# Operands of the first two heads written straight from PSUM, and the start-up work in another order

### What is the reference?

```python
xn = layernorm(x)
# attention: 16 heads of rank 64 for each of the 4 batches
xq = einsum('btd,hrd->bthr', xn, Q)
xk = einsum('bud,hrd->buhr', xn, K)
attn = softmax(einsum('bthr,buhr->bthu', xq, xk) / sqrt(128), axis=3)
a = einsum('bthu,bud,hde->bte', attn, xn, VO)
# experts: each token goes to its best one, if that has room
gates = softmax(tokens @ wg); expert_idx = argmax(gates)
h = relu(dispatched @ w1 + b1); y = h @ w2 + b2
out = x + a + gate * y[token]
```

### What was edited?

Heads 0 and 1 get weights of their own: each head's 64 rows of `Q` and of `K` are loaded twice, into both halves of the partitions (`qk_twice`), transposed and split (`w_twice`). Their four projections land in four PSUM banks with queries or keys in all 128 partitions; ScalarE and VectorE write `q_hh`, `k_1h`, `k_hl` and `q_ml` from there. The projections of heads 2 and 3 are both made in the step before the first one; heads 4 on keep their place. In a projection's semaphore counts two are now subtracted. The statistics of batches 1 to 3 stand together behind the split of the first tokens, the weights' transposes 0 and 1 behind the first projections, the transposes and splits 2 and 3 behind the routing logits; the VO loads are issued by ScalarE behind the first operands, the second square root behind those loads, and the high part of batch 0's tokens (`xa`) behind ScalarE's normalising. GpSimd's own program is as it was.

The diff, without the declarations of the semaphores:

```diff
@@ -104,6 +104,9 @@
+        qk_twice = probs[0][:, 0:4 * D].rearrange("p (c d) -> p c d", c=4)
+        w_twice = [p_lo[1][:, i, :] for i in range(2)]
@@ -145,12 +148,13 @@
-        WT = [OUT[1], OUT[0], M[0], M[1]]
+        WT = [OUT[1], OUT[0], OUT[1], OUT[0]]
+        first_bank = [SCbank[1], SCbank[2], SCbank[3], SCbank[0]]
...
-            return SCbank[s.n + 1] if isinstance(s.n, int) and s.n < 3 else OUT[1][:, :]
+            return OUT[0] if isinstance(s.n, int) and s.n == 3 else OUT[1]
@@ -263,10 +272,8 @@
-            for k in range(-4, -1):
-                one(0, k)
+            one(0, -1)
             yield "scales"
-            one(0, -1)
             yield "tokens"
@@ -296,6 +303,13 @@
+        def made_in(quad, k):
+            a4 = Step(quad, k + 4)
+            if isinstance(quad, int) and quad == 0 and k == -1:
+                return [Step(0, 2), a4]
+            return [a4] if a4.real() else []
@@ -321,16 +335,15 @@
-                if b == 0:
-                    sp.dma_start(qk_raw[:, 0, :, :], Q.rearrange("(g two) r d -> (two r) g d", two=2)).then_inc(qk_raw_in, 16)
-                    sp.dma_start(qk_raw[:, 1, :, :], K.rearrange("(g two) r d -> (two r) g d", two=2)).then_inc(qk_raw_in, 16)
+            sp.dma_start(qk_raw[:, 0, :, :], Q.rearrange("(g two) r d -> (two r) g d", two=2)).then_inc(qk_raw_in, 16)
+            sp.dma_start(qk_raw[:, 1, :, :], K.rearrange("(g two) r d -> (two r) g d", two=2)).then_inc(qk_raw_in, 16)
...
-                    sp.wait_ge(proj_made, s.n - 1)
+                    sp.wait_ge(proj_made, s.n - 3)
@@ -368,34 +381,19 @@
-                    if k == -4:
-                        q, keys = Step(0, 0), Step(0, 1)
-                        sp.wait_ge(hi_ok, 1)
-                        lay_out_queries(q, 0, q)
-                        sp.wait_ge(lo_ok, 2)
-                        lay_out_keys(q, 0, keys)
-                        lay_out_low_queries(q, 0, q)
-                        lay_out_keys_again(q, 0, keys)
-                        lay_out_queries(keys, 1, q)
-                        lay_out_keys(keys, 1, keys)
-                        lay_out_low_queries(keys, 1, q)
-                        lay_out_keys_again(keys, 1, keys)
-                    elif k == -3:
-                        pass
-                    elif k % 2 == 0:
-                        sp.wait_ge(lo_ok, a4.n + 1)
+                    if k % 2 == 0:
+                        sp.wait_ge(lo_ok, a4.n - 1)
                         lay_out_queries(a4, 0, a4)
...
                         lay_out_low_queries(a4, 1, a3)
-                        sp.wait_ge(lo_ok, a4.n + 1)
+                        sp.wait_ge(lo_ok, a4.n - 1)
                         lay_out_keys(a3, 0, a4)
...
                     else:
-                        sp.wait_ge(lo_ok, a4.n + 1)
+                        sp.wait_ge(lo_ok, a4.n - 1)
                         lay_out_keys(a3, 0, a4)
@@ -439,7 +437,8 @@
-            for k in range(-4, 2):
+            lay_out_shift(Step(0, 0))
+            for k in range(-2, 2):
@@ -656,14 +655,33 @@
+            for part, rows_ in ((0, slice(0, R)), (0, slice(R, P)), (1, slice(0, R)), (1, slice(R, P))):
+                act.dma_start(qk_twice[rows_, part:4:2, :], (Q, K)[part][0:2, :, :].rearrange("h r d -> r h d")).then_inc(twice_in, 16)
             root(0, 0, NT)
+            act.wait_ge(twice_made, 1)
+            act.activation(w_twice[0], M[0], ACT.Copy).then_inc(twice_hi_ok, 1)
+            high_tokens(0)
+            for h in range(2):
+                q, keys = first_bank[2 * h], first_bank[2 * h + 1]
+                act.wait_ge(first_made, 2 * h + 1)
+                act.activation(q_hh[h][:, :], q, ACT.Copy).then_inc(q_hh_in[h], 32)
+                act.wait_ge(first_made, 2 * h + 2)
+                if h == 0:
+                    act.wait_ge(pad_ok, 9)
+                act.activation(k_1h[h][R:P, :], keys[R:P, :], ACT.Copy).then_inc(k_1h_in[h], 16)
+                act.activation(k_hl[h][0:R, :], keys[0:R, :], ACT.Copy).then_inc(k_hl_in[h], 16)
             act.dma_start(VOp[:, :, 0:D], VO.rearrange("h d e -> d h e")).then_inc(vo_in, 16)
             act.dma_start(vo0[:, :, :], VO[:, 0:1, :].rearrange("h o e -> o h e").to_broadcast([D, H, D])).then_inc(vo_in, 16)
+            root(1, NT, TILES)
             w_high(0)
             w_high(1)
-            high_tokens(0)
-            act.activation(xa[:, 0, 0, :, :], xn[:, 0:NT, :], ACT.Copy).then_inc(xa_hi_ok, 1)
+            act.wait_ge(wg_in, 16)
+            act.activation(wg_r[:, 0, :], wg_sb[:, :], ACT.Copy).then_inc(wg_hi_ok, 1)
+            act.wait_ge(scale_ok, 1)
+            for t in range(NT, TILES - NT):
+                act.activation(xn[:, t, :], acc[:, t // NT, t % NT, :], ACT.Identity,
+                               bias=ln[:, 2, t:t + 1], scale=ln[:, 3, t:t + 1]).then_inc(xn_rest_ok, 1)
+            act.activation(unused[:, :], ln[:, 0, 0:1], ACT.Exp)
@@ -711,33 +729,25 @@
                     high_part(1)
-                if isinstance(s1.n, int) and 0 <= s1.n < 4:
+                if isinstance(s1.n, int) and 1 <= s1.n < 4:
                     act.wait_ge(row_ok, s1.n + 1)
...
                                   shift_rows[0:P:32, :]).then_inc(shift_in[s1.par], 16)
-                if a4.real():
-                    act.wait_ge(proj_made, a4.n + 1)
+                for made in made_in(quad, k):
+                    act.wait_ge(proj_made, made.n - 1)
                     laid_out(act, quad, k, *([(k_hl_in, 32), (k_1h_in, 16)] if k % 2 else [(q_hh_in, 32)]))
-                    act.activation(hi_part(a4), proj_bank(a4)[:, :], ACT.Copy).then_inc(hi_ok, 1)
+                    act.activation(hi_part(made), proj_bank(made)[:, :], ACT.Copy).then_inc(hi_ok, 1)
...
                 if part == "scales":
-                    w_high(2)
-                    w_high(3)
-                    act.wait_ge(wg_in, 16)
-                    act.activation(wg_r[:, 0, :], wg_sb[:, :], ACT.Copy).then_inc(wg_hi_ok, 1)
-                    root(1, NT, TILES)
-                    act.activation(unused[:, :], ln[:, 0, 0:1], ACT.Exp)
-                    act.wait_ge(scale_ok, 1)
-                    for t in range(NT, TILES - NT):
-                        act.activation(xn[:, t, :], acc[:, t // NT, t % NT, :], ACT.Identity,
-                                       bias=ln[:, 2, t:t + 1], scale=ln[:, 3, t:t + 1]).then_inc(xn_rest_ok, 1)
+                    act.activation(xa[:, 0, 0, :, :], xn[:, 0:NT, :], ACT.Copy).then_inc(xa_hi_ok, 1)
                 elif part == "tokens":
...
+                    w_high(2)
+                    w_high(3)
                     act.wait_ge(xn_last_ok, NT)
@@ -814,17 +824,36 @@
+            def first_low(h):
+                q, keys = first_bank[2 * h], first_bank[2 * h + 1]
+                dve.wait_ge(q_hh_in[h], 32)
+                if h == 0:
+                    dve.wait_ge(pad_ok, 9)
+                dve.tensor_tensor(from_blocked(q_ml[h][R:P, :]), from_natural(q[R:P, :]), from_natural(q_hh[h][R:P, :].bitcast(fp32)),
+                                  ALU.subtract).then_inc(q_ml_in[h], 16)
+                dve.wait_ge(k_1h_in[h], 16)
+                dve.tensor_tensor(k_hl[h][R:P, :], keys[R:P, :], k_1h[h][R:P, :].bitcast(fp32), ALU.subtract).then_inc(k_hl_in[h], 16)
             link(statistics(0))
...
             normalise(0, NT)
-            statistics(1)
+            dve.wait_ge(twice_hi_ok, 1)
+            dve.tensor_tensor(w_twice[1], M[0], w_twice[0].bitcast(fp32), ALU.subtract).then_inc(twice_ok, 1)
+            low_tokens(0)
+            for b in range(1, B):
+                last = statistics(b)
+            link(last)
+            first_low(0)
+            moments(NT, TILES)
+            first_low(1)
+            link(scales(1, NT, TILES))
+            dve.scalar_tensor_tensor(ln[:, 2, NT:TILES], meanvar[:, NT:TILES, 0], -1.0, ln[:, 3, NT:TILES],
+                                     ALU.mult, ALU.mult).then_inc(scale_ok, 1)
             w_low(0)
             w_low(1)
-            low_tokens(0)
-            for b in range(2, B):
-                last = statistics(b)
-            link(last)
+            dve.wait_ge(wg_hi_ok, 1)
+            dve.tensor_tensor(wg_r[:, 1, :], wg_sb[:, :], wg_r[:, 0, :].bitcast(fp32), ALU.subtract).then_inc(wg_ok, 1)
@@ -878,11 +907,11 @@
-                if a4.real():
-                    dve.wait_ge(hi_ok, a4.n + 1)
+                for a in made_in(quad, k):
+                    dve.wait_ge(hi_ok, a.n - 1)
...
-                    made, hi, lo = proj_bank(a4)[:, :], hi_part(a4).bitcast(fp32), lo_part(a4)
-                    if k % 2 == 0:
+                    made, hi, lo = proj_bank(a)[:, :], hi_part(a).bitcast(fp32), lo_part(a)
+                    if a.slot % 2 == 0:
@@ -890,17 +919,7 @@
             for part in steps(dve, one):
-                if part == "scales":
-                    moments(NT, TILES)
-                    w_low(2)
-                    w_low(3)
```

(74 more changed lines are left out.)

### What does the profiler show before the change?

One profiled execution on the slowest core, in us unless ns is written; L12 is line 12 of the kernel. 1 busy time (PEld: TensorE's weight loads), 2 busy tenths in 40 slices (PEclk: granted clock), 3 DMA queues, 4 the chain that ended last, 5 costly groups with the idle time before them and its releaser, 6 DMA issues.

```text
span 549.4 us, 10539 instructions
## 1 busy us (share of the span) xinstructions
PE 521.5 (95%) x2633; PEld 433.8 (79%) x2633; DVE 465.3 (85%) x829; ACT 398.1 (72%) x682; POOL 93.8 (17%) x116
## 2 busy tenths in 40 slices
PE   3479999989999999999999999999999999999996
PEld 3367888868988888888888878888888878888884
DVE  5687989976647999999999998999999999999983
ACT  2576878862215888888888878888888878888885
POOL 6254870005214744000000020000000100000000
PEclk9698999999999999999999999999999999999999
DMA  9985875553545665555555555555555655555510
GB/s 247 212 239 146 223 173 129 125 125 107 155 129 136 174 179 134 134 134 124 129 129 132 123 151 125 130 134 129 125 124 130 171 123 125 125 130 134 115 55 23
DMA packets 62116, 76.71 MB, mean 140 GB/s; under 512 B 9152, under 2 KB 34512, under 8 KB 62096
## 3 DMA queue, kind: packets, MB, share of 16 engines
q1 hardware_dynamic: 56240, 67.79, 52.4%
q0 software_dynamic: 2176, 6.05, 3.6%
q10 hardware_dynamic: 3680, 2.63, 2.0%
HBM read 11.29 MB, written 4.72 MB: 29 GB/s over the span
## 4 chain that ended last, share of the span: by engine, by line
PE 87%; DVE 4%; ACT 3%; issue 2%; DMA 2%; SPq 1%; ACTq 1%; DVEq 0%
PE M L1027 10%; PE SC L1040 10%; PE OUT L1056 10%; PE OUT L1055 10%; PE OUT L1054 10%; PE SC L1041 10%; PE OUT L1082 9%; PE OUT L1106 2%; PE OUT L1105 2%; PE OUT L1107 2%; PE OUT L1171 2%; PE M L1171 2%; DVE negmax L840 1%; PE SC L1160 1%; DMA k_hl<-lo_made 1%
## 5 line engine op out<-in xcount | busy, mean ns | idle before, releaser
L686 ACT ACTIVATE probs<-SC 128x1024 f32<-128x1024 f32 x128 | 133.6, 1043 | 71.1 <-PE SC L1041 71.1
L848 DVE TENSOR_TENSOR p_lo<-probs,p_hi 128x1024 fp32r<-128x1024 f32 x128 | 156.7, 1225 | 26.2 <-ACT p_hi L695 25.9
L840 DVE TENSOR_REDUCE negmax<-M 128x1 f32<-128x512 f32 x256 | 164.2, 683 | 6.3 <-PE M L1027 2.6
L695 ACT ACTIVATE p_hi<-SC 128x1024 fp32r<-128x1024 f32 x128 | 134.7, 1052 | 0.1
L1040 PE MATMUL SC<-q_hh,k_hl 128*128 128x512 f32 x256 | 101.8, 398 | 1.8 <-DMA q_ml<-shift_rows 1.8
L1041 PE MATMUL SC<-q_ml,k_1h 128*128 128x512 f32 x256 | 101.0, 395 | 0.0
L1056 PE MATMUL OUT<-p_lo,xa_cur 128*128 128x512 f32 x252 | 100.5, 399 | 0.0
L1055 PE MATMUL OUT<-p_hi,xa_cur 128*128 128x512 f32 x252 | 100.4, 398 | 0.0
L1054 PE MATMUL OUT<-p_hi,xa_cur 128*128 128x512 f32 x252 | 100.3, 398 | 0.0
L1027 PE MATMUL M<-k_hl,q_hh 128*128 128x512 f32 x256 | 88.4, 424 | 10.1 <-DMA k_hl<-lo_made 6.7
L679 ACT ACTIVATE y_sb<-OUT,rden 128x128 f32<-128x128 f32 x256 | 80.6, 378 | 3.5 <-DVE rden L855 3.5
(11 more groups left out here) (168 smaller groups left out, 532.4 us busy)
## 6 DMA issues: line engine op xcount, KB each, us to landing
q_hh<-hi_made SPq DMA_DIRECT2D x124, 128.0 KB, 2.3
k_hl<-hi_made SPq DMA_DIRECT2D x62, 128.0 KB
k_hl<-lo_made SPq DMA_DIRECT2D x62, 128.0 KB
q_ml<-lo_made SPq DMA_DIRECT2D x62, 128.0 KB, 2.4
k_1h<-hi_made SPq DMA_DIRECT2D x62, 128.0 KB, 2.3
w_cur<-W SPq DMA_DIRECT2D x60, 128.0 KB
w_cur<-in_L_ffn_w SPq DMA_DIRECT2D x14, 256.0 KB, 2.9
xa_cur<-xa POOLq DMA_DIRECT2D x8, 256.0 KB, 3.3
```

The source lines that it names most:

```text
L686: act.activation(probs[half][:, :], SC[half][:, :], ACT.Exp, scale=SCALE)
L695: act.activation(p_hi[s.par][:, half * 2:half * 2 + 2, :].rearrange("p n t -> p (n t)"), SC[half][:, :], ACT.Exp, scale=SCALE).then_inc(p_ ...
L840: dve.tensor_reduce(negmax[:, j * 32:j * 32 + 1], M[j % 2], AX.X, ALU.max, negate=True).then_inc(max_ok, 1)
L848: dve.tensor_tensor(lo, probs[half][:, :], hi.bitcast(fp32), ALU.subtract).then_inc(p_lo_ok, 1)
```

### How fast was the old version?

| | |
|---|---|
| time, median of 3 runs | 550.92 us (550.62 to 551.41) |
| profiled execution: its own time / its span | 551.19 us / 549.4 us |
| granted TensorE clock, mean over the span | 0.986 |
| busy share: PE, DVE, ACT, POOL | 95%, 85%, 72%, 17% |
| PE busy in 0 to 10, 10 to 20, 20 to 30 us | 2.08, 4.34, 7.37 us |
| PE busy in 30 to 40, 40 to 50, 50 to 60 us | 7.83, 9.24, 10.00 us |
| PE busy in 60 to 100 and 100 to 540 us | 40.00 and 436.38 us |
| chain that ended last, shares of the span | PE 87%, DVE 4%, ACT 3%, DMA 2%, issue 2% |

### Faster or slower?

Run time went up by 1.4%.

| | before | changed |
|---|---|---|
| first comparison, median | 550.87 us (550.62 to 551.41, 4 executions) | 559.19 us (555.90 to 559.65, 4 executions) |
| second comparison, median | 552.11 us (549.31 to 554.03, 14 executions) | 556.38 us (555.93 to 559.40, 5 executions) |
| ratio, first comparison | | 1.0137 (1.0097 to 1.0177) |
| ratio, second comparison | | 1.0091 (1.0055 to 1.0127) |
| profiled execution: its own time / its span | 551.19 / 549.4 us | 559.65 / 557.8 us |

The change makes the kernel slower, by about 1%. The changed kernel's executions differ by up to 3.8 us among themselves, so differences of a microsecond are better read from the traces than from the medians.

What follows compares the result with a forecast made beforehand. The prediction took the start-up chain ahead of TensorE's gapless stretch from about 50 us to set the time: 550.9 + 0.7 for later tokens + 1.3 for weight splits, about 552.9 us. It predicted 552.5 us, between 547.8 and 555.5 us.

Steps and rivals of the forecast that it cites:

- the longer order behind the scales: Start-up after the second scales: table load and token high copy precede GpSimd's subtraction and four tiles, previously run beside ScalarE's.
- the 0.7 us for the later tokens: End of the start-up chain: tokens complete at about 31.3 us against 30.6 us, adding 0.7 us.
- The removed layout wait of 5.44 us: Before the first maxima product: its layout DMA wait from 16.74 us goes, so it can start near 15 us.
- The square root of the second scales: On ScalarE, behind six operand copies and both VO issues: runs at about 18.3 us instead of 19.22 us.
- Both VO issues: On ScalarE ahead of the square root: 3.2 us allowed for both, as less traffic competes by then.
- Six operand copies: On ScalarE ahead of the VO issues: 0.6 us each, from about 11.4 to 15 us.
- eight tiles, 3.17 us: Normalising behind the second scales, which take 1.6 us: eight normalised tiles take 3.17 us.
- the table load and the high copy, 2.1 us: Behind the eight tiles: 2.1 us, and only then GpSimd's subtraction, 1.5 us, and its four tiles, 3.15 us.
- The weight splits: On VectorE, moved from 17.75 us to behind the routing chain, right ahead of head 2's maxima: 1.3 us more.
- The other side: Start-up: VO issues under 2 us, weight splits in VectorE's waiting time, about 548 us; 0.29 for faster by over 0.2%.
- From about 50 us on TensorE is busy without a gap: After start-up: TensorE has no gap, so only what moves the start of that stretch moves the time.

### Why the forecast had the direction right and the size wrong

The forecast was 552.5 us (547.8 to 555.5), slower by 0.3%, with a chance of 0.48 for slower. Measured were 559.19 us against 550.87 us, and 556.38 us against 552.11 us in a second comparison. The direction came out for the reason given, the longer order behind the scales. The size failed: of the sum 550.9 + 0.7 + 1.3, the 0.7 us for the later tokens was the term that was too small, with 5.2 us measured in the first profiled execution and 3.9 us in the second.

**The main cause** is that the new start-up order completes the normalised, transposed tokens 5.2 us later, at 35.79 us instead of 30.60 us, and the routing and the steps that keep TensorE busy stand behind them. 4.0 us of that lie between the second set of layer norm scales, for batches 1 to 3 (ready at 20.72 us before, at 21.92 us after), and the tokens. With the high copy of batch 0's tokens (`xa`) made by ScalarE ahead of its wait for the scales, this stretch took 2.0 us less and the kernel 554.0 us; with the transposes also freed of their wait for the low part of head 3, it took 9.44 us against 9.88 us before the change. Only the first of these steps is seen in the time: the second kernel took 554.29 us. In its profile the tokens were complete 0.6 us earlier than in the first kernel's, but TensorE's next projection waited for the DMA of its weights, and the routing was decided 0.2 us later. The second cause is TensorE's clock. The first twelve projection matmuls ran 0.43 us apart, as they do where the granted clock is at its lower level of 1.2 GHz; before the change the first projections ran 0.23 us apart, behind 20 transposes, of which the new order leaves 8. With filler transposes ahead of them they ran 0.23 us apart again, at 2.4 GHz, the scales came 1.7 to 2.6 us earlier than in the two profiled executions of the changed kernel, and the kernel took 555.08 us, which by itself is not clear of noise. With `xa` early, the filler, and two weight splits moved later, it took 552.36 us, a ratio of 1.0013 (0.9986 to 1.0041) to the kernel before. That is how much of the loss these three give back together; the share of each in the time is not separated.

Step by step:

- *The removed layout wait of 5.44 us doesn't reach the end, as VectorE is held by the second scales.* Right. The first maxima product started at 18.32 us instead of 22.27 us, and VectorE read it at 23.23 us, 0.16 us later than before, behind the scales and two weight splits of 1.29 us together.
- *The square root of the second scales runs at about 18.3 us.* Wrong: 20.42 us. Both VO issues took 2.55 us (0.78 and 1.77), less than the 3.2 us allowed. Six operand copies were put at 11.4 to 15 us, and ran from 13.85 to 18.89 us. A part of that was put too early at any clock: with the filler work they ran from 12.70 to 16.31 us. The rest is the clock, which the forecast left out: they waited for matmuls 0.43 us apart. TensorE had idled until 8.69 us and done only eight transposes since. With the filler work the square root ran at 17.80 us.
- *Behind the scales come eight tiles, 3.17 us, then the table load and the high copy, 2.1 us; the tokens follow 11.4 us behind the scales.* This is the step that failed most: 13.87 us, 2.5 us too little, against 2.0 us by which the scales themselves were put too early. The copy stands behind the whole step in which heads 2 and 3 are projected. ScalarE made it at 28.45 us, right behind the high part of head 3, while the forecast had it start at 18.3 + 1.6 + 3.17 + 1.5 = 24.6 us. 2.0 us of these 3.9 us come from the later scales, and nearly all the rest from the projections in between and the two copies made of them. GpSimd's subtraction and four tiles followed, to 33.9 us. The Trainium skill says in "PSUM — Partial Sum Buffer", section "Engine vs sequencer instructions", that the queues of ScalarE, VectorE and GpSimd are strictly first in, first out; this trace agrees, with GpSimd idle for 20.73 us in front of a subtraction whose four following tiles had their scales at 21.92 us. The rule was known. The place of the copy in ScalarE's order was read wrongly.
- *The tokens are complete 0.7 us later.* Wrong: 5.2 us, and 3.9 us in the second profiled execution.
- *The weight splits add 1.3 us behind the routing.* They took 1.28 us and stood on the chain of waits, as said. Their net price is open. From the routing to the places of the tokens the changed kernel took 1.2 us more than the 8.58 us of the kernel before. But of the other kernels with the splits still there two took 8.59 and 8.69 us and one 9.77 us, with their half-clock stretches at different times. With them moved behind the maxima of head 2 the kernel took 555.97 us, a ratio of 1.0073 (1.0043 to 1.0103), which overlaps the changed kernel's 1.0091 (1.0055 to 1.0127).
- *The other side: the square root near 16 us, and 548 us.* No run came there. The earliest square root was at 17.80 us, with the filler work.
- *From about 50 us on TensorE is busy without a gap, so the time moves only by what moves the start of that stretch.* Not quite. TensorE idled for 1.82 us near 115 us before the change and for 1.96 us near 122 us after it, and the sum had no term for the clock there or anywhere. Behind the places the first profiled execution lost 1.5 us more; it had one stretch at half clock near 124 us, worth at most 1.7 us by estimate, that the second did not have. The range, 547.8 to 555.5 us, was too narrow for a kernel whose nine executions lie between 555.90 and 559.65 us.

Not settled: why the first comparison gave 1.0137 and the second 1.0091. The intervals overlap, and the half-clock stretches of the two profiled executions may account for a part.

### What carries over to other kernels?

When instructions are moved in one engine's order, walk that engine's new order to the instruction that another engine waits for, with everything that lies between; here one copy of 0.6 us, placed behind a step, held GpSimd's untouched program and with it every token. A wait that is taken away is worth only the distance to the next thing that its reader waits for, here 0. The same goes for a repair: where one more wait was taken away and the tokens were complete 0.6 us earlier, the next projection waited for a DMA, and the time did not fall. And where a new order takes work away ahead of TensorE's first long stretch, here 12 of 20 transposes, that stretch should also be priced at the lower clock level, matmul by matmul.

### What did the runs show of the hardware?

- The clock of the same program differs between executions. In the changed kernel all twelve first projection matmuls ran 0.43 us apart, the spacing of 1.2 GHz, in one execution, and only the first eight in another. The granted clock in the records was 1.00 for that stretch all the same, so there the spacing tells more than the clock row. The Trainium skill says in "TensorE: Matmul & The Clock Gate", section "What's actually happening", that the number of matmuls at the low clock varies from run to run; the traces agree, with seven, eight and eleven intervals of 0.42 us or more between the first projection matmuls of kernels with the same code up to there. The second scales were ready at 20.33 us in the first of these and at 22.17 us in one of the last; 0.55 us of that is the later start of the first transposes, at 8.36 and 8.91 us.
- Transposes that compute nothing raised the clock for the work behind them: with 24 and 8 of them in TensorE's pauses the projections ran 0.23 us apart instead of 0.43 us, in both profiled kernels that had them.
- The clock can fall behind a short pause in work that is otherwise full. In the changed kernel TensorE idled for 1.96 us up to 123.17 us, and the granted clock was 0.50 from 124 to 126 us; in the kernel before it idled for 1.82 us up to 115.72 us, and the granted clock stayed at 1.00. With the high copy made early, the clock fell to 0.50 behind a pause of only 1.79 us, so the length of the pause alone does not tell the cases apart.
- The price of a DMA issue is not fixed. The same broadcast VO load held ScalarE for 3.10 us in the kernel before, with the DMA engines' busy share at 1.16 meanwhile, and for 1.77 us in the changed kernel, with that share at 0.60; over the seven profiled executions with the new order it was 1.45 to 1.86 us. That the load of the queues is the reason is likely, and no run varied it alone.
- A copy out of PSUM by ScalarE costs the same for 64 partitions as for 128: 0.59 and 0.60 us at 512 columns. Writing high keys in two half copies thus took 0.59 us twice.
